# Reordered context and weight loads, and expert weights split by two engines, in a fused perceiver block

**Trace summary.** How to read it: one execution, slowest core, us unless ns; L and a number is a source line. 1 busy time by engine, 2 the same in 40 slices (tenths; PEclk the granted TensorE clock), 3 DMA queues, 4 the chain that set the end, 5 groups by cost and what they waited for, 6 DMA issues and landing times. The chain is left out here.

```text
span 891.0 us, 10858 instructions
## 1 busy us (share of the span) xinstructions
PE 805.4 (90%) x3894; PEld 667.5 (75%) x3894; DVE 561.9 (63%) x772; ACT 415.6 (47%) x707; POOL 449.3 (50%) x277
## 2 busy tenths in 40 slices
PE   4999999999999949999885688999999898897987
PEld 3878888888888838777764588977888676686865
DVE  5325444544454428974499988643583769999792
ACT  5446554555455427653445455522141255564550
POOL 1655444654476416966367991160012256587552
PEclk9999999999999979999998799999999999899999
DMA  8333232322232062320203100200221658796761
GB/s 319 95 96 95 95 95 95 95 95 94 95 95 71 1 259 74 117 95 1 95 1 141 48 1 1 96 1 1 95 95 47 236 197 283 270 351 220 267 204 47
DMA packets 43524, 104.27 MB, mean 117 GB/s; under 512 B 3024, under 2 KB 4304, under 8 KB 42960
## 3 DMA queue, kind: packets, MB, share of 16 engines
q1 hardware_dynamic: 43472, 103.59, 34.2%
HBM read 102.53 MB, written 1.05 MB: 116 GB/s over the span
## 5 line engine op out<-in xcount | busy, mean ns | idle before, releaser
L989 POOL TENSOR_TENSOR piece_lo<-piece,piece_hi 128x2048 fp32r<-128x2048 f32 x22 | 110.2, 5010 | 153.4 <-ACT piece_hi L975 152.9
L755 DVE TENSOR_TENSOR partial_max<-partial_max,banks 128x512 f32<-128x512 f32 x60 | 41.2, 687 | 147.5 <-PE banks L459 147.5
L684 POOL TENSOR_TENSOR ctx_lo<-ctx,ctx_hi 128x512 fp32r<-128x512 f32 x64 | 84.5, 1320 | 88.2 <-ACT ctx_hi L570 88.0
L684 POOL TENSOR_TENSOR ctxT_lo<-ctxT,ctxT_hi 128x512 fp32r<-128x512 f32 x64 | 82.8, 1294 | 89.5 <-ACT ctxT_hi L566 89.3
L989 DVE TENSOR_TENSOR piece_lo<-piece,piece_hi 128x2048 fp32r<-128x2048 f32 x32 | 112.1, 3523 | 6.2 <-ACT piece_hi L975 5.9
L457 PE MATMUL banks<-g_hi,ctxT_hi 128*128 128x512 f32 x256 | 100.6, 393 | 3.6 <-DVE g_lo L838 2.5
L502 PE MATMUL banks<-probsT_hi,ctx_hi 128*128 128x512 f32 x256 | 101.5, 396 | 0.4 <-issue 0.4
L503 PE MATMUL banks<-probsT_hi,ctx_lo 128*128 128x512 f32 x256 | 100.4, 392 | 0.0
L504 PE MATMUL banks<-probsT_lo,ctx_hi 128*128 128x512 f32 x256 | 100.2, 391 | 0.0
L459 PE MATMUL banks<-g_lo,ctxT_hi 128*128 128x512 f32 x256 | 100.1, 391 | 0.0
L458 PE MATMUL banks<-g_hi,ctxT_lo 128*128 128x512 f32 x256 | 100.1, 391 | 0.0
(11 more groups left out here) (253 smaller groups left out, 1938.6 us busy)
## 6 DMA issues: line engine op xcount, KB each, us to landing
ctxT<-in_ctxT SPq DMA_DIRECT2D x32, 512.0 KB, 3.6
ctx<-in_ctx SPq DMA_DIRECT2D x32, 512.0 KB, 3.3
piece<-in_rt_gate SPq DMA_DIRECT2D x16, 1024.0 KB, 5.1
piece<-in_rt_up SPq DMA_DIRECT2D x16, 1024.0 KB, 5.4
piece<-in_rt_down SPq DMA_DIRECT2D x16, 1024.0 KB, 5.2
w_qv<-in_W_qv SPq DMA_DIRECT2D x4, 1024.0 KB, 7.8
w_q<-in_Wq SPq DMA_DIRECT2D x1, 2048.0 KB, 8.0
w_o<-in_Wo SPq DMA_DIRECT2D x1, 2048.0 KB, 8.3
```

Of the source, the lines that this page charges most:

```text
L684: return pool.tensor_tensor(out, raw, hi.bitcast(F32), ALU.subtract)
L755: dve.tensor_tensor(part, part, ps[:, score_bank(n), :], ALU.max).then_inc(maxed, 1)
L989: eng.tensor_tensor(lo[:, :, :], raw[:, :, :], hi[:, :, :].bitcast(F32), ALU.subtract).then_inc(self.lo_made[n % self.SLOTS], 1)
```

**Starting point.**

| what | value |
|---|---|
| time, median of 3 runs (lowest, highest) | 894.79 us (892.88, 895.5) |
| the profiled execution's own time, its span | 892.78 us, 891.0 us |
| busy over the span: TensorE, VectorE, ScalarE, GpSimd | 90%, 63%, 47%, 50% |
| low parts of pieces on VectorE (L989), 32 of them | 112.1 us, mean 3523 ns |
| low parts of pieces on GpSimd (L989), 22 of them | 110.2 us, mean 5010 ns |
| high parts of pieces on ScalarE (L975), 40 of them | 76.0 us, mean 1915 ns |
| loads of pieces, 1 MB each, median to landing | 5.1 to 5.4 us |

**Task.**

```
x = x + xattn(layernorm(x), ctx)     # ctx: 8192 x 512, bidirectional attention over the context
x = x + attn(layernorm(x), ...)      # causal, 16 heads, 4 key/value heads, rotary
x = x + ffn(layernorm(x), ...)

def xattn(enc, ctx):                 # one batch
    S = (enc @ w1)[:, None] + (ctx @ w2)[None, :] + (enc * w3) @ ctx.T + b
    hq = softmax(S, 1) @ ctx
    hc = softmax(max(S, 1)) @ enc
    return concat([enc, hq, enc * hq, enc * hc]) @ W_qv + b_qv

def ffn(x):                          # E = 8 experts, inner width 1024, one expert per token
    score, own = sigmoid(max(x @ gate_w)), argmax(x @ gate_w)
    shared = swiglu(x, sh_gate, sh_up, sh_down)
    routed = swiglu(x * score, rt_gate[own], rt_up[own], rt_down[own])
    return shared + routed
```

**Modification.** In the context loop each `ctx` load is issued in the turn in which its slot comes free, and the four parts of `W_qv` are issued one per turn between the last context loads. The expert weights are laid out on the host as 54 contiguous pieces of 128 x 2048. ScalarE makes the high part of every piece from 6 on and VectorE the low part; GpSimd makes neither. The first six pieces stay with GpSimd, in the self-attention.

```diff
-            for q in range(SLOTS, PAIRS + 10):
+            for q in range(SLOTS, PAIRS + 9):
                 if q < PAIRS:
                     load_ctxT(q)
-                if q == PAIRS:
+                if SLOTS <= q - 9:
+                    load_ctx(q - 9)
+                if q == PAIRS + 3:
                     sp.wait_ge(scored, TILES)
-                    sp.dma_start(m.w1[:, :, :], d["W_qv"][0]).then_inc(w14_loaded, 16)
-                    sp.dma_start(m.w4[:, :, :], d["W_qv"][3]).then_inc(w14_loaded, 16)
-                    sp.dma_start(m.w2[:, :, :], d["W_qv"][1]).then_inc(w23_loaded, 16)
-                    sp.dma_start(m.w3[:, :, :], d["W_qv"][2]).then_inc(w23_loaded, 16)
-                if SLOTS <= q - 9 < PAIRS:
-                    load_ctx(q - 9)
+                if PAIRS + 3 <= q < PAIRS + 7:
+                    k = (0, 3, 1, 2)[q - PAIRS - 3]
+                    sp.dma_start((m.w1, m.w2, m.w3, m.w4)[k][:, :, :], d["W_qv"][k]).then_inc(w14_loaded if k % 3 == 0 else w23_loaded, 16)
...
+def laid_pieces(arrays):
+    laid = []
+    for e, name, half in piece_order():
+        w = arrays["sh_" + name] if e == SHARED else arrays["rt_" + name][e]
+        w = w[half * 4 * P:(half + 1) * 4 * P] if name == "down" else w[:, half * 512:(half + 1) * 512]
+        laid.append(w.reshape(4, P, 512).transpose(1, 0, 2))
+    return np.ascontiguousarray(np.stack(laid))
...
     def load(self, sp, n):
-        e, name, half = self.order[n]
-        w = self.d["sh_" + name] if e == self.SHARED else self.d["rt_" + name][e]
-        if name == "down":
-            w = w[half * 4 * P:(half + 1) * 4 * P, :].rearrange("(c p) n -> p c n", p=P)
-        else:
-            w = w[:, half * 512:(half + 1) * 512].rearrange("(c p) n -> p c n", p=P)
-        sp.dma_start(self.m.piece[n % self.SLOTS][0][:, :, :], w).then_inc(self.loaded[n % self.SLOTS], 16)
+        sp.dma_start(self.m.piece[n % self.SLOTS][0][:, :, :], self.d["pieces"][n]).then_inc(self.loaded[n % self.SLOTS], 16)
...
         def _(pool):
...
-                if n % BY_POOL == BY_POOL - 1:
-                    pieces.lo(pool, n)
...
         def _(act):
...
                 for n in range(before, min(end, count)):
-                    if n % BY_VECTOR:
-                        pieces.scalar_hi(act, n)
+                    pieces.scalar_hi(act, n)
...
         def _(dve):
...
                 for n in range(before, min(end, count)):
-                    if n % BY_VECTOR == 0:
-                        pieces.vector_hi(dve, n)
-                    if n % BY_POOL != BY_POOL - 1:
-                        pieces.lo(dve, n)
+                    pieces.lo(dve, n)
```

More of the change, by code:

```diff
@@ L935, in _, with piece_order @@
                     ln.vector_lo(dve, t - 1)
+SHARED = -1
+def piece_order():
+    order = [(SHARED, name, half) for name, half in (
+        ("gate", 0), ("up", 0), ("gate", 1), ("up", 1), ("down", 0), ("down", 1))]
+    for e in range(E):
+        order += [(e, "gate", 0), (e, "up", 0), (e, "gate", 1), (e, "up", 1)]
+        if e:
+            order += [(e - 1, "down", 0), (e - 1, "down", 1)]
+    return order + [(E - 1, "down", 0), (E - 1, "down", 1)]
+def laid_pieces(arrays):
[5 more added lines that the diff above has]
+    return np.ascontiguousarray(np.stack(laid))
 class Pieces:
     SLOTS = 6
-    SHARED = -1
     def __init__(self, m, d, sem):
         self.m, self.d = m, d
[L946 to L952, removed]
+        self.order = piece_order()
         self.loaded = [sem(f"piece_loaded{k}") for k in range(self.SLOTS)]
@@ L975, in scalar_hi @@
         act.activation(hi[:, :, :], raw[:, :, :], ACT.Copy).then_inc(self.hi_made[n % self.SLOTS], 4)
-    def vector_hi(self, dve, n):
-        raw, hi = self.raw_loaded(dve, n)
-        dve.tensor_copy(hi[:, :, :], raw[:, :, :]).then_inc(self.hi_made[n % self.SLOTS], 4)
     def pool_hi(self, pool, n, zeros):
@@ L1430, in feed_forward @@
     count = len(pieces.order)
-    BY_POOL = 3
-    BY_VECTOR = 6
     ps = m.ps
@@ L1449, in _ @@
                     sp.wait_ge(first_used, before // 2 + 1)
-                elif e == pieces.SHARED:
+                elif e == SHARED:
                     sp.wait_ge(sh_out if name == "down" else sh_in, 4 * (half + 1) if name == "up" else NT)
@@ L1492, in shared_part @@
                 for name, bank in (("gate", k % 2), ("up", 2 + k % 2)):
-                    n = pieces.number(pieces.SHARED, name, k // 4)
+                    n = pieces.number(SHARED, name, k // 4)
                     hi, lo = pieces.wait(pe, n)
@@ L1565, in _ @@
             for half in range(2):
-                n = pieces.number(pieces.SHARED, "down", half)
+                n = pieces.number(SHARED, "down", half)
                 hi, lo = pieces.wait(pe, n)
@@ L2055 @@
     arrays["consts"] = constants()
+    arrays["pieces"] = laid_pieces(arrays)
+    for name in ("sh_gate", "sh_up", "sh_down"):
+        del arrays[name]
     ctx = arrays["ctx"].reshape(PAIRS, 2 * P, D)
```

**Effect.** Run time went down by 3.9%.

| | before | after |
|---|---|---|
| median of 4 runs (lowest, highest), us | 894.92 (892.88, 895.5) | 859.24 (858.09, 860.15) |
| the profiled execution's own time, its span, us | 892.78, 891.0 | 859.07, 857.3 |

The ratio of the times is 0.9605, with a 95% interval of 0.9585 to 0.9624. The forecast was 861 us, within 852 to 873.

What follows compares the result with a forecast made beforehand. The prediction took TensorE to be held up in two stretches, the end of the context loop and the experts: 894.8 - 14 - 20 = 861 us, range 852 to 873.

Steps and rivals of the forecast that it cites:

- The end of the loop: End of the context loop: asking for the context tile before the output weights removes TensorE's 12.0 us stall; gain 14 us.
- slow matmuls: Behind the stall ending the context loop: about nine matmuls at 0.63 instead of 0.39 us, 2 us to go.
- The experts: Expert stage: without GpSimd's sixteen, VectorE makes 48 low parts in 110 us; 15.4 us of waits go; net gain 20 us.
- slowed matmuls: Expert stage, behind the waits for low parts: some 35 matmuls 0.24 us too slow, 8 us, most of which should go.
- The prediction's other reading: Expert stage: transfers or ScalarE cause the 6.10 us; 48 low parts take 293 us on VectorE, time near 943 us.
- The exclusion: Expert stage: VectorE makes a low part in 2.29 us with GpSimd idle, 6.10 us beside GpSimd's own of 5.06.
- the eight high copies: Expert stage: VectorE loses its eight high copies to ScalarE, which has room at 1.9 us each; no separate gain given.
- The loss: First expert: piece 11's low part precedes product and selection copies on VectorE; TensorE waits 1.9 + 2.3 us more, about 5 with clock.
- quicker selections: First expert, in the feed-forward: quicker selection gives back 2 us of the about 5 us lost over piece 11.
- The contiguous pieces: Expert weight loads: pieces laid out on the host shorten loads that are not waited for; gain nothing.

**Why the prediction was right.**

It gave 861 us, 14 less at the end of the context loop and 20 less in the feed-forward. The kernel took 859.24 us. The main cause is the splitting of the expert weights: VectorE no longer works beside GpSimd's long subtractions, which held it up, and TensorE no longer waits for VectorE's low parts. Made alone, the new splitting gives a ratio of 0.974, 23.6 us less. The second cause is the order of the loads at the end of the context loop, 13.6 us in the traces.

**The end of the loop.** The prediction was that the next context tile, queued behind four 1 MB weights, held up ScalarE and so TensorE for 12.0 us, plus 2 us of slow matmuls. Measured: 11.7 us of idle time and 1.9 us of busy time of TensorE gone, 13.6 us together. In the trace before, the sync engine waited at the weights until the last score, at 316.8 us, and issued the tile's load only at 318.9; the tile was split at 330.2, 11.3 us later, where a context load takes 3.3 us in the median. In the new order the same tile was asked for at 292.2 us, and no weight is waited for. With the reordering alone the kernel took 878.3 us, 17.3 less by the ratio of 0.9807; some 4 us of that are not explained by the loop, whose end came 13.4 us sooner.

**The experts.** The prediction was that VectorE and GpSimd exclude each other, that without GpSimd's sixteen subtractions VectorE makes 48 low parts in 110 us, and that 15.4 us of waits and 8 us of slowed matmuls go, 23.4 us. Measured: 48 in 111.5 us, no wait for a low part left, and 24.3 us less from the end of the gathering on, of which 9.4 us are busy time of TensorE (669 matmuls before, 668 after). The prediction's other reading, that the transfers or ScalarE made the low parts long, falls: behind the gathering of the changed kernel ScalarE was busier than before (95 of 151 us, where it was 85 of 175) and the transfers too (0.73 where it was 0.68), and the low parts took 2.36 us all the same (2.37 with the splitting alone, on the old layout of the loads). The exclusion itself is shown: sixteen useless subtractions on GpSimd, put into the changed kernel, raised VectorE's low parts from a mean of 2.36 to 3.64 us, 61.4 us in all, and the time to 911.61 us. The Trainium skill, "SBUF — State Buffer", section "Who interferes with whom", says that a VectorE instruction with two inputs in SBUF contends with a GpSimd instruction that reads SBUF, and one with at most one such input, outside the 2-port modes, does not. The traces agree on the first and on instructions with an input in PSUM: the low parts, both inputs in SBUF, went from 2.29 to 6.10 us beside GpSimd, while the low parts of the activations, with one input in PSUM, took 677 ns with the useless subtractions and 681 ns without. VectorE's high copies, with a single input, went from 1.21 to 4.96 and 5.60 us beside GpSimd; whether they ran in a 2-port mode no run here shows.

**What the prediction lumped together.** It put the eight high copies that VectorE loses beside the low parts, without a term of their own. Given to ScalarE alone, they save 9.9 us. They took VectorE 17.8 us, 8.1 of it because two of them ran beside a GpSimd subtraction, and VectorE was 94% busy in part of the expert stretch (56.65 of 60 us). What the low parts would save if they alone were moved was not run, so how the 23.6 us divide between the two is not shown.

**The loss.** The prediction was that the low part of piece 11, now on VectorE ahead of the first expert's product, costs some 5 us, of which 2 come back by quicker selections (the making of the 0/1 matrices that pick out an expert's tokens), 3 in all. Measured: up to the end of the gathering the feed-forward took 3.1 us longer. The wait for the copies of the turned selection rose from 1.4 to 6.0 us, the selections fell from 7.37 to 4.18 us, and TensorE's wait of 2.1 us for them went. With that low part on GpSimd again the first wait fell to 1.4 us, but the selections took 9.54 us beside it and two smaller GpSimd instructions, and TensorE waited 4.3 us for them; the kernel took 857.76 us, no measurable gain.

**The contiguous pieces.** Nothing was forecast, and alone they gave a ratio of 1.0002 (0.9988 to 1.0017).

**Not foreseen, and open.** In the trace of the changed kernel one stretch of the self-attention took 32.01 instead of 31.01 us, with the granted clock at 0.88 instead of 0.94. That is not the change's doing. The whole self-attention took 227.3 us in the kernel before and 228.4 in the changed one, but also 228.4 with only the high copies moved, which touches nothing there, and 227.3 in the changed kernel with one low part back on GpSimd. What sets the one or the other was not found. And the parts made alone multiply to 0.9807 x 1.0002 x 0.974 = 0.9554, where the whole gave 0.9605: about 5 us of the gains do not add. The profiled spans do not show that loss (10.5 us less with the reordering alone and 21.3 with the splitting alone, 33.7 with both), and the reordering's three untraced executions, 4 us faster than its traced one, may hold most of it; it was not settled.

**What to carry to other kernels.**

Before an elementwise stage is shared between VectorE and GpSimd, look at one and the same instruction with the other engine idle and busy: if it lengthens by about as long as the two overlap, the second engine adds little or nothing. Here the work was better kept on VectorE, and the copies better given to ScalarE. A load queue that works in order passes a wait on to everything behind it (here the wait of the weights held the load of a context tile back from 292.2 to 318.9 us); put loads in the order in which their conditions come true, and big ones that are needed late between small ones that are needed soon. A wait of TensorE costs more than its length: count the slow matmuls that follow it (here two fifths of the gain in the feed-forward).

**What the runs showed of the hardware.**

- One GpSimd subtraction of 128 x 2048 (5.56 us in the mean) cost VectorE 3.8 us when VectorE was full of two-input SBUF subtractions, although the two share no data. In one traced pair of the kernel before, VectorE's low part ran beside GpSimd's for 3.95 us and took 3.81 us longer (6.10 instead of 2.29). As many elements take GpSimd 4.6 us and VectorE 2.29 us, and a third of the low parts on GpSimd was a net loss: with all high parts on ScalarE the kernel took 886.11 us while GpSimd kept that third, and 872.16 us with VectorE making them all.
- VectorE's instructions with an operand in PSUM kept their 0.67 to 0.69 us beside a busy GpSimd. The small selections, from one SBUF tile and scalars, did not: sixteen took 4.18 us alone and 7.37 us, in the kernel before, beside one GpSimd subtraction. Nor did copies of 128 x 2048 from SBUF to SBUF: 1.21 us alone, 4.96 and 5.60 us when they began just behind a GpSimd subtraction.
- After a wait of TensorE, matmuls of 0.39 us took 0.63 us, with a granted clock of 0.50 (331.5 to 335 us of the kernel before, behind the wait of 12.0 us): the lower of the clock's two levels, 1.2 instead of 2.4 GHz. In the feed-forward 8.7 us of busy time went beside 12.4 us of idle time, so the waits alone would have shown about three fifths of the gain.
